# Two quantisation scales: the maximum over the partitions made by TensorE in place of GpSimd, and a padding memset in two parts

**Trace summary.** The page is one execution under the profiler, slowest core; times in us unless marked ns, Lnnn a source line. Parts: engine busy times, 40 slices in busy tenths (PEclk is TensorE's granted clock), DMA queues, the critical chain, the costliest instruction groups (busy, mean ns, idle before and its releaser), DMA issues. The chain is left out here.

```text
span 1264.9 us, 19412 instructions
## 1 busy us (share of the span) xinstructions
PE 1022.2 (81%) x5497; PEld 672.8 (53%) x5504; DVE 878.5 (69%) x1698; ACT 682.7 (54%) x1150; POOL 259.7 (21%) x290
## 2 busy tenths in 40 slices
PE   1899999990773667058999999999999999999880
PEld 0688877880321445023446656566566665665560
DVE  5578888886795797166786686766867668675326
ACT  4455555552784673005656665666656666556422
POOL 3114444452230554230000010000100001000013
PEclk9999999995896788558999999999999999999985
DMA  6533333320100022222222222222222122210007
GB/s 201 189 106 106 105 105 105 105 88 9 33 28 10 18 87 93 98 82 80 81 76 80 62 72 65 72 74 66 66 69 69 65 75 66 71 40 19 1 18 236
DMA packets 79695, 97.66 MB, mean 77 GB/s; under 512 B 39328, under 2 KB 60704, under 8 KB 75552
## 3 DMA queue, kind: packets, MB, share of 16 engines
q1 hardware_dynamic: 74208, 91.25, 23.8%
q10 hardware_dynamic: 5440, 5.83, 1.4%
HBM read 66.40 MB, written 30.15 MB: 76 GB/s over the span
## 5 line engine op out<-in xcount | busy, mean ns | idle before, releaser
L1568 DVE TENSOR_REDUCE heads_minus_max<-banks 128x1 f32<-128x512 f32 x512 | 342.3, 687 | 179.0 <-PE banks L1699 176.6
L1490 ACT ACTIVATE heads_prob<-banks 128x512 f32<-128x512 f32 x512 | 293.1, 595 | 194.7 <-PE banks L1687 184.5
L1699 PE MATMUL banks<-heads_k_stack,heads_q_stack 96*128 96x512 f32 x512 | 216.2, 427 | 42.7 <-DMA heads_k_stack<-k_scratch 38.4
L1687 PE MATMUL banks<-heads_q_stack,heads_k_stack 98*128 98x512 f32 x512 | 221.2, 434 | 8.4 <-DMA heads_q_stack<-heads_shift_lo 7.2
L1687 PEld LDWEIGHTS banks<-heads_q_stack,heads_k_stack 98*128 98x128 f32 x512 | 96.8, 189 | 121.4 <-ACT heads_prob L1490 93.1
L1699 PEld LDWEIGHTS banks<-heads_k_stack,heads_q_stack 96*128 96x128 f32 x512 | 100.4, 197 | 74.3 <-DMA heads_k_stack<-k_scratch 39.4
L1712 PE MATMUL banks<-heads_prob,heads_values 128*32 128x512 f32 x1024 | 137.2, 608 | 1.2 <-ACT heads_prob L1490 0.4
L1658 POOL TENSOR_TENSOR heads_var_eps<-heads_mv,heads_eps_c 128x4 f32<-128x4 f32 x8 | 1.6, 199 | 557.6 <-DVE heads_mv L1629 557.6
L1671 PE MATMUL banks<-heads_x_parts,weights 128*128 128x512 f32 x288 | 85.7, 409 | 3.2 <-DVE heads_x_parts L1587 3.2
L1671 PE MATMUL banks<-c_parts,weights 128*128 128x512 f32 x288 | 84.1, 404 | 0.0
L1671 PEld LDWEIGHTS banks<-heads_x_parts,weights 128*128 128x128 f32 x288 | 53.0, 192 | 25.4 <-ACT heads_gate_g L1524 5.9
(11 more groups left out here) (236 smaller groups left out, 1730.0 us busy)
## 6 DMA issues: line engine op xcount, KB each, us to landing
heads_q_stack<-q_scratch SPq DMA_DIRECT2D x64, 256.0 KB
heads_k_stack<-k_scratch SPq DMA_DIRECT2D x64, 256.0 KB
mask_in<-in_mask SPq DMA_DIRECT2D x8, 1024.0 KB, 5.6
k_scratch<-attend_k SPq DMA_DIRECT2D x64, 128.0 KB
v_scratch<-attend_v SPq DMA_DIRECT2D x32, 168.0 KB, 6.1
heads_values<-v_scratch SPq DMA_DIRECT2D x32, 168.0 KB, 12.5
ctx_in<-in_ctxT SPq DMA_DIRECT2D x8, 512.0 KB, 6.4
x<-in_x SPq DMA_DIRECT2D x8, 512.0 KB, 6.1
```

What stands on the lines that cost most here:

```text
L1490: nc.scalar.activation(prob[:, kc % 2, head, :], s2[st % 2], ACT.Exp, scale=0.25).then_inc(s["exp_done"], 1)
L1568: nc.vector.tensor_reduce(minus_max[:, ahead // 16 % 2, tile, head:head + 1], s1[st % 2], AX_X, ALU.max, negate=True).then_inc(s["max_done ...
L1687: nc.tensor.matmul(s2[st % 2], k_st[g][0:ROWS, head, kc * P:(kc + 1) * P], q_st[g][0:ROWS, head, :], start=True, stop=True).then_inc(s["s2 ...
L1699: nc.tensor.matmul(s1[st % 2], q_st[g][0:FULL, head, tile * P:(tile + 1) * P], k_st[g][0:FULL, head, :], start=True, stop=True).then_inc(s ...
```

**Starting point.**

| | before |
|---|---|
| time, median of 3 runs (lowest to highest) | 1268.26 us (1265.88 to 1269.09) |
| the profiled execution: time, and span | 1266.7 us, 1264.9 us |
| busy share of TensorE, VectorE, ScalarE, GpSimd | 81%, 69%, 54%, 21% |
| opening of ffn_up, 303.5 to 309.6 us: TensorE, VectorE, ScalarE, GpSimd busy | 0.00, 0.48, 1.49, 0.37 us |
| the rest of it, 309.6 to 316.7 us | 0.00, 6.08, 1.09, 3.51 us |
| opening of ffn_down, 390.5 to 397.8 us | 1.22, 1.44, 1.49, 0.38 us |
| the rest of it, 397.8 to 404.8 us | 0.00, 3.91, 4.58, 0.00 us |
| TensorE's granted clock: from 303.5 to 323.0 us; 323.0 to 328.0; 328.0 to 340.0 | 0.50; 0.86; 1.00 |
| the same: from 390.5 to 404.8 us; 404.8 to 412.0; 412.0 to 425.0; 425.0 to 440.0 | 0.50; 0.66; 0.54; 0.94 |

**Task.**

```python
def _act_fake_quant(x, clip_factor):
    scale = jax.nn.sigmoid(clip_factor) * jnp.max(jnp.abs(x)) / QMAX      # QMAX = 127
    return jnp.clip(_ste_round(x / scale), -QMAX - 1.0, QMAX) * scale
xq = _act_fake_quant(x, clip_x[0])                                        # x: (8, 512, 256)
gate = jnp.einsum('bsh,ih->bsi', xq, _weight_fake_quant(w_gate))          # i: 704
up = jnp.einsum('bsh,ih->bsi', xq, _weight_fake_quant(w_up))
h = _act_fake_quant(jax.nn.silu(gate) * up, clip_down[0])
return jnp.einsum('bsi,hi->bsh', h, _weight_fake_quant(w_down))
```

**Change tried.** In quant_scale the maximum of each partition (128x1) now scales the identity to a diagonal of 128x128 on VectorE; TensorE multiplies a matrix of ones with it in fp32, so that every partition of bank 7 holds all 128 maxima as a row; VectorE takes the maximum of that row from the bank. GpSimd's partition_all_reduce is gone from both openings. The matrix of ones is written by GpSimd in both stages; in ffn_down it was written by VectorE. In ffn_up the memset of the padding (64 partitions x 4096) is split: batch 0's 512 columns at the start, the other 3584 once the integers of batch 0 are done, and VectorE's products of h wait for both.

```diff
--- before.py
+++ after.py
@@ -775,36 +775,37 @@
 WO1, WF, UF, WI, UI, WC, UC, WXO, UCO = range(9)
 
 
-def quant_scale(m, sb, which):
-
+def quant_scale(m, sb, which, ones, diag):
 
     nc, A, sem = m["nc"], m["A"], m["sem"]
-    exp_done, top_done, all_done = (sem(f"{which}_{k}") for k in ("exp_done", "top_done", "all_done"))
+    exp_done, diag_done, all_full = (sem(f"{which}_{k}") for k in ("exp_done", "diag_done", "all_full"))
     work = sb(f"{which}_work", [P, 8])
     e, one_e, sig, top, top_all, part = (work[:, n:n + 1] for n in range(6))
     col = 0 if which == "x_scale" else 1
+    bank = m["psum"][7][:, 0:P]
 
     def on_act(act):
         nc.scalar.activation(e, m["clips"][:, col:col + 1], ACT.Exp, scale=-1.0).then_inc(exp_done, 1)
 
     def on_dve(dve, chain, between=None):
-        nc.vector.tensor_reduce(top, m["row_max"][:, col, 0:B], AX_X, ALU.max).then_inc(top_done, 1)
+        chain.link(nc.vector.tensor_reduce(top, m["row_max"][:, col, 0:B], AX_X, ALU.max))
+        nc.vector.tensor_scalar(diag, m["ident"][:, :], top, None, ALU.mult).then_inc(diag_done, 1)
         if between:
             between()
         dve.wait_ge(exp_done, 1)
         chain.link(nc.vector.tensor_scalar(one_e, e, 1.0, None, ALU.add))
         chain.link(nc.vector.reciprocal(sig, one_e))
-        dve.wait_ge(all_done, 1)
+        dve.wait_ge(all_full, 1)
+        chain.link(nc.vector.tensor_reduce(top_all, bank, AX_X, ALU.max))
         chain.link(nc.vector.tensor_tensor(part, sig, top_all, ALU.mult))
         chain.link(nc.vector.tensor_scalar(m["scales"][:, col, 0:1], part, 1.0 / QMAX, None, ALU.mult))
         chain.link(nc.vector.reciprocal(m["scales"][:, col, 1:2], m["scales"][:, col, 0:1]))
 
-    def on_pool(pool):
-        pool.wait_ge(top_done, 1)
-        nc.gpsimd.partition_all_reduce(top_all, top, P, REDUCE_MAX).then_inc(all_done, 1)
-        pool.wait_ge(all_done, 1)
-
-    return on_act, on_dve, on_pool
+    def on_pe(pe):
+        pe.wait_ge(diag_done, 1)
+        nc.tensor.matmul(bank, ones, diag, start=True, stop=True).then_inc(all_full, 1)
+
+    return on_act, on_dve, on_pe
 
 
 def ffn_up(m, sb):
@@ -820,12 +821,14 @@
     raw = sb("late_raw", [P, KC, D])
     gate_sx = sb("gate_sx", [P, IC])
     up_sx = sb("up_sx", [P, IC])
-    on_act, on_dve, on_pool = quant_scale(m, sb, "x_scale")
+    ones, diag_x = sb("ones", [P, P]), sb("diag_x", [P, P])
+    on_act, on_dve, on_pe = quant_scale(m, sb, "x_scale", ones[:, :], diag_x[:, :])
     scale_ready, ratio_done, clip_done, int_done = (sem(f"up_{k}") for k in ("scale_ready", "ratio_done", "clip_done",
                                                                              "int_done"))
     tr_full, tr_out, gate_full, up_full, silu_done, h_done = (sem(f"up_{k}") for k in (
         "tr_full", "tr_out", "gate_full", "up_full", "silu_done", "h_done"))
     raw_in, raw_hi, raw_lo, chain_s, pad_done = (sem(f"up_{k}") for k in ("raw_in", "raw_hi", "raw_lo", "chain", "pad_done"))
+    ones_done = sem("up_ones_done")
     passed = {k: sem(f"up_passed_{k}") for k in ("sp", "act", "dve")}
     gate_bank = lambda i: psum[i % 3]
     up_bank = lambda i: psum[3 + i % 3]
@@ -939,17 +942,20 @@
                                                ALU.mult, ALU.add)
             chain.link(last)
             quantise(0)
-            dve.wait_ge(pad_done, 1)
+            dve.wait_ge(pad_done, 2)
             with dve.Fori(0, B - 1) as b:
                 combine(b)
             combine(B - 1, ahead=False)
 
         @block.gpsimd
         def _(pool):
-            on_pool(pool)
-
-            nc.gpsimd.memset(h[I_LAST:P, IC - 1, :], 0.0).then_inc(pad_done, 1)
+            nc.gpsimd.memset(ones[:, :], 1.0).then_inc(ones_done, 1)
+            pool.wait_ge(ones_done, 1)
+            nc.gpsimd.memset(h[I_LAST:P, IC - 1, 0:S], 0.0).then_inc(pad_done, 1)
             pool.wait_ge(pad_done, 1)
+            pool.wait_ge(int_done, 1)
+            nc.gpsimd.memset(h[I_LAST:P, IC - 1, S:], 0.0).then_inc(pad_done, 1)
+            pool.wait_ge(pad_done, 2)
 
             def cut(n):
                 pool.wait_ge(raw_hi, n + 1)
@@ -994,6 +1000,8 @@
                     if i == 4:
                         transposes(b + 1)
 
+            pe.wait_ge(ones_done, 1)
+            on_pe(pe)
             transposes(0)
             batch(0)
             with pe.Fori(1, B - 1) as b:
@@ -1022,10 +1030,10 @@
     round_c = sb("round_c", [P, 2])
     eps_c = sb("eps_c", [P, ST])
     stats, mv, rs, var_eps = sb("stats", [P, ST, 6]), sb("mv", [P, ST, 2]), sb("rs", [P, ST]), sb("var_eps", [P, ST])
-    on_act, on_dve, on_pool = quant_scale(m, sb, "h_scale")
+    on_act, on_dve, on_pe = quant_scale(m, sb, "h_scale", ones[:, :], xn[:, 0, 0:P])
     names = ("scale_ready", "diag_done", "row_full", "row_done", "rounded", "clipped", "h_ready", "down_full",
              "scaled_done", "x_new", "ln_done", "rs_done", "xn_done", "xt_full", "xt_hi", "xt_lo", "q_full", "q_hi", "q_lo",
-             "x_biased", "chain", "pool", "bo_in", "ones_done")
+             "x_biased", "chain", "pool", "bo_in", "ones_done", "ones_of_pool")
     s = {k: sem(f"down_{k}") for k in names}
     q1_out = [sem(f"down_q1_out{n}") for n in range(2)]
     down_bank = lambda a: psum[a]
@@ -1106,7 +1114,6 @@
             nc.vector.memset(eps_c[:, :], EPS).then_inc(s["ones_done"], 1)
 
             def between():
-                nc.vector.memset(ones[:, :], 1.0)
                 for c in range(KC):
                     last = nc.vector.tensor_scalar(diag[:, c, :], m["ident"][:, :], m["down_s"][:, c:c + 1], None, ALU.mult)
                 last.then_inc(s["diag_done"], 1)
@@ -1186,7 +1193,7 @@
 
         @block.gpsimd
         def _(pool):
-            on_pool(pool)
+            nc.gpsimd.memset(ones[:, :], 1.0).then_inc(s["ones_of_pool"], 1)
             pool.wait_ge(s["bo_in"], 16)
             pool.wait_ge(s["ones_done"], 1)
             steps = Chain(pool, s["pool"])
@@ -1206,6 +1213,8 @@
 
         @block.tensor
         def _(pe):
+            pe.wait_ge(s["ones_of_pool"], 1)
+            on_pe(pe)
             pe.wait_ge(s["diag_done"], 1)
             for c in range(KC):
                 last = nc.tensor.matmul(row_bank[:, c * P:(c + 1) * P], ones[:, :], diag[:, c, :], start=True, stop=True)
```

**After the run.** Run time went down by 0.99%.

The kernel after the change took 1254.76 us (median of 4 runs, 1252.63 to 1256.12) against 1267.07 us before (median of 4, 1265.21 to 1269.09): 12.3 us less, a ratio of 0.9901 with a 95% interval of 0.9878 to 0.9924. The profiled execution took 1256.12 us.

The account below looks back on a forecast made before the run. It took the serial chain making the quantisation scale as the bound in both feed-forward openings; 4.6 + 2.75 + 4.4 = 11.75, less 0.25, gave 1268.26 - 11.5 = 1256.8 us, range 1253.0 to 1260.5.

Parts of the forecast that it names:

- the scale chain: Opening of ffn_up: diagonal, product and row maximum take about 1.4 us in place of the all-reduce's 6.0; 4.6 us gained.
- the held operation: Opening of ffn_up: the padding memset holds off VectorE's 128x32 operation (2.92 us, normally about 0.16); splitting it gains 2.75 us.
- Down stage: Opening of ffn_down: TensorE's product is ready before the exponential; maximum done at 392.74, not handed over after 397.07; 4.4 us gained.
- The sum: Both openings: 4.6 + 2.75 + 4.4 = 11.75 us, less 0.25, so 11.5 us gained: 1268.26 to 1256.8 us.
- The 0.25 us: Taken off the summed gain of 11.75 us for waits on ones and for late cuts on GpSimd.
- the clock: Behind both openings: TensorE's granted clock, 0.50 there, may rise some us earlier or later; sets most of the range.
- Its way to a slower time: Down stage: clock rises late, some 12 us more work at half speed, gain paid back, 1269 us; chance of slower 0.02.

**Why the prediction was right, and what it had not seen.**

**The main cause.** Most of the 12.3 us is the time in which GpSimd was being prepared for its all-reduce while everything else waited: it started 5.5 us after the maxima were ready in the up stage (ffn_up) and 5.8 in the down stage (ffn_down), for an instruction of 0.38 us. With one spare all-reduce put ahead of the down stage in the kernel before, the real one started 0.10 us after its maxima, and the kernel took 1262.65 us against 1267.25: the preparation alone is worth 4.6 us there. TensorE's way costs 2.01 us in the up stage in place of 5.99, and in the down stage it is done before the exponential. In the two traces that is 3.98 and 4.38 us; another 2.68 us came from the padding memset, which no longer holds up a VectorE operation. In the Trainium skill, "GPSIMD Engine Reference", section "Instruction dispatch", the first call to newly loaded code costs GpSimd about 6 us more (5.95 measured, counted from MODIFY_POOL_CONFIG on and less the wait for events). The trace agrees: from the MODIFY_POOL_CONFIG in GpSimd's queue to the start of the all-reduce 5.7 us passed in the up stage and 5.9 in the down stage (303.5 to 309.23, 390.8 to 396.69), and 5.9 before the spare one.

**Up stage, the scale chain: forecast 4.6 us gained, measured 3.98.** The forecast put 1.4 us for the diagonal, the product and the maximum over the row, and that term was mis-sized: they took 2.01. The product took 0.77 us and not 0.6, and the diagonal 0.62 and not 0.2, because the early part of the memset ran beside it; in the down stage, with no memset beside it, the diagonal took 0.29. With the memset whole it took 3.61 us and ended 0.08 us after the memset.

**Up stage, the held operation: forecast 2.75 us gained, measured 2.68.** The forecast said that the padding memset on GpSimd held up VectorE's scaling of 128x32, which went from 2.92 to 0.24 us (the forecast had put about 0.16 for it). That was an inference from two ends 0.03 us apart; with the memset split and nothing else changed it was 0.24 too, so it is shown. In the Trainium skill, "SBUF — State Buffer", section "SBUF: two separate sides", the pair of ports that VectorE and GpSimd share is an exclusive lock between a GpSimd operation and a VectorE operation that uses both ports: the one that starts first has it for its whole length, and the other waits. The trace agrees in that both held operations, of 128x32 and of 128x128, ended with the memset. Who started first it does not bear out for the whole memset: there the diagonal is listed 0.02 us ahead of the memset (303.96 and 303.98) and was held all the same, and 0.02 us may be less than the profile can tell. Three operations of 128x1 ran in 0.15 to 0.16 us inside the memset before, so not every VectorE operation is held.

**Down stage: forecast 4.4 us gained, measured 4.38.** The forecast said that the exponential would limit once the all-reduce is gone, and it does: the product is done at 385.30 us and the sigmoid at 385.64. With the all-reduce back in this stage alone the kernel took 1259.62 us, 4.9 above the change.

**The sum: forecast 1256.8 us, measured 1254.76.** Of the 2.0 us between them 1.2 are the baseline, 1268.26 us in the forecast and 1267.07 in the comparison. Against the same baseline, 11.5 us were forecast and 12.3 measured, with an interval of 9.6 to 15.5. In the profiled executions the two openings gave 11.03 us for 11.75 (6.65 + 4.38). The 0.25 us that the forecast took off for waits on the matrix of ones and on GpSimd did not show: the ones were there at 304.72 us and the diagonal at 305.38, and GpSimd was idle for 1.47 us before it clipped batch 1. Beyond the openings, 1.00 us was lost in code ahead of the change, and 0.32 were gained behind it. Another 1.15 us were gained in batch 0 of the up stage, where TensorE reached 2.4 GHz 5.0 us after its first transpose and not 7.5. This is luck, as far as the traces show: from the first transpose of batch 0 to that of batch 1 the kernels before and after took 9.16 and 8.00 us, but a kernel with the up stage of before took 7.99 and one with the up stage of after 8.82. So it is partly chance that the profiled difference, 11.5 us, is what was forecast. The forecast had named the clock as open, in both directions. Its way to a slower time, a clock that rises late in the down stage, did not come: from the first product of that stage to the end the traces differ by 0.3 us.

**What it had not seen: the two parts are not independent.** The forecast added 2.75 us for the split as if it stood alone. Put into the kernel before by itself, the split makes it 4.1 us slower (1271.37 against 1267.25 us); with the product alone 8.4 us are gained (1258.88 us), and the split on top gains 4.1 more, of which the trace puts 3.0 on the diagonal that is no longer held. The reason is a second preparation: behind an all-reduce, GpSimd's first ordinary tensor operation starts 6.7 to 7.1 us late. Before, that was hidden while VectorE and TensorE prepared batch 0. A late memset in front of it pushes it onto the path of batch 1, whose values GpSimd clips before VectorE rounds them. Two runs show it. With the late part of the memset on VectorE, so that the return to ordinary operations starts at once, the split gives its gain (1264.16 against 1268.46 us). With an addition of 0.19 us put between the two parts, the addition took the 6.78 us of waiting, and the operation behind the late memset came 0.07 us after it; the kernel then took as long as before (1268.59 against 1268.46 us), as the late memset now came later itself. So the product does not only remove two preparations from the path; by removing a hidden one behind the first it makes the split worth having.

**What to carry to other kernels.**

An instruction that is short and starts late is not cheap: measure from the moment its input is ready, and look at its queue for a reconfiguration. If GpSimd must do such an instruction, run one like it while it is idle, with no ordinary operation between the two; otherwise a product of ones with a diagonal and a maximum over the row does it in about 2 us, and where the stage waits for something else anyway, those are hidden too. Read a gain of about 1 us that goes with TensorE's clock in several traces before crediting it to a change. A wait that ends with another engine's event can hide a preparation in front of it, so before work is put ahead of a GpSimd operation, look whether that operation is the first of its kind behind a special one; and of two changes made together, test each alone before it is credited with a gain.

**What the runs showed of the hardware.**

- An all-reduce behind ordinary operations started 5.5 to 6.3 us after its input was ready (ten of them, in six kernels), and the first ordinary tensor operation behind an all-reduce had 6.7 to 7.1 us of idle time before it (five kernels). The second all-reduce in a row started 0.10 us after its input, and a memset behind an all-reduce 0.06 us after it (309.67 - 309.61).
- A GpSimd memset held VectorE's scaling of 128x32 and of 128x128 to its end (2.92 us for 0.24, 3.61 for 0.29), and did not hold two multiplications and a reciprocal of 128x1 that VectorE began inside it (0.15 to 0.16 us).
- TensorE's granted clock went from 0.50 to 1.00 between 4.8 and 7.7 us after the first transpose of batch 0 in the eight profiled kernels; two kernels with the same up stage differed by 2.7 us in it (4.8 and 7.5), another two by 1.9 (5.0 and 6.9).
- VectorE's memset of 64x3584 took 3.04 us, GpSimd's 3.08.
